# Final mixing of a small language-model tower as 32-row matmuls on four row groups and eight banks, with its additions shared by three engines

**Profiler page.** One profiled execution on the slowest core, in us unless ns is written; L12 is line 12 of the kernel. 1 busy time (PEld: TensorE's weight loads), 2 busy tenths in 40 slices (PEclk: granted clock), 3 DMA queues, 4 the chain that ended last, 5 costly groups with the idle time before them and its releaser, 6 DMA issues.

```text
span 707.9 us, 18160 instructions
## 1 busy us (share of the span) xinstructions
PE 604.6 (85%) x4522; PEld 404.5 (57%) x4523; DVE 527.1 (74%) x2219; ACT 466.9 (66%) x1107; POOL 299.1 (42%) x512
## 2 busy tenths in 40 slices
PE   3879999887996998789699899989629999999948
PEld 2647767665774766567467677767414444444423
DVE  4367888876885887588678888888575777777776
ACT  1338778765784786567478778878816777777700
POOL 5222365553563555356355566554657720000000
PEclk9989999998999999899899999999958999999979
DMA  2453333342333233233324334231035642222107
GB/s 56 144 118 79 82 101 105 83 96 57 96 107 84 74 83 93 57 92 102 90 63 101 79 96 115 60 83 53 31 112 166 165 113 69 67 67 68 36 1 237
DMA packets 109141, 63.39 MB, mean 90 GB/s; under 512 B 14326, under 2 KB 105987, under 8 KB 109083
## 3 DMA queue, kind: packets, MB, share of 16 engines
q1 hardware_dynamic: 100594, 49.61, 27.0%
q0 software_dynamic: 6176, 12.66, 5.8%
q10 hardware_dynamic: 2313, 0.53, 0.3%
HBM read 23.87 MB, written 13.71 MB: 53 GB/s over the span
## 4 chain that ended last, share of the span: by engine, by line
PE 55%; DVE 23%; issue 13%; DMA 2%; SPq 2%; ACT 1%; DVEq 1%; ACTq 1%; POOL 1%
PE ps_score L594 9%; PE ps_turn L594 9%; DVE scored L969 7%; PE ps_turn L1146 7%; PE ps_score L1132 5%; PE ps_val L1169 5%; PE bank_b L1238 4%; PE ps_turn L1154 3%; DVE hres L1053 3%; SPq L674 2%; DVE xn L1061 2%; PE bank_b L1278 2%; DVE row_max L969 2%; PE bank_c L1250 2%; DVE stats L1070 2%
## 5 line engine op out<-in xcount | busy, mean ns | idle before, releaser
L969 DVE CUSTOM_DVE_ANT_0 scored<-ps_score,arena 128x256 f32<-128x256 f32 x512 | 201.0, 414 | 51.7 <-PE ps_score L1132 26.1
L826 ACT ACTIVATE probs<-ps_turn 128x512 f32<-128x512 f32 x256 | 149.9, 603 | 73.3 <-PE ps_turn L1146 54.1
L1146 PE MATMUL ps_turn<-ident,scored 128*128 128x128 f32 x1024 | 156.9, 276 | 0.7 <-ACT probs L826 0.6
L749 POOL DMA_INDIRECT expert_rows<-xn,slot_i x128 | 127.5, 996 | 70.7 <-issue 43.3
L529 DVE TENSOR_TENSOR scored<-scored,probs 128x512 f32 x144 | 99.7, 693 | 44.5 <-ACT probs L447 44.5
L1146 PEld LDWEIGHTS ps_turn<-ident,scored 128*128 128x128 f32 x1024 | 120.6, 143 | 7.5 <-ACT probs L826 1.4
L1132 PE MATMUL ps_score<-arena 96*128 96x256 bf16 x512 | 100.9, 280 | 22.6 <-DVE row_max L969 19.7
L818 ACT ACTIVATE scored<-scored,minus_max 128x256 f32<-128x256 f32 x256 | 115.6, 505 | 0.0
L594 PE MATMUL ps_score<-w1T,probs 128*128 x144 | 73.8, 608 | 0.2 <-ACT probs L441 0.2
L594 PE MATMUL ps_turn<-w1T,probs 128*128 x144 | 72.4, 599 | 0.0
L1132 PEld LDWEIGHTS ps_score<-arena 96*128 96x128 bf16 x512 | 38.3, 99 | 56.9 <-DVE row_max L969 33.2
(11 more groups left out here) (218 smaller groups left out, 1005.2 us busy)
## 6 DMA issues: line engine op xcount, KB each, us to landing
arena<-qk_part SPq DMA_DIRECT2D x384, 64.0 KB
probs<-expert_rows SPq DMA_DIRECT2D x72, 64.0 KB, 1.8
xnT<-expert_rows SPq DMA_DIRECT2D x72, 64.0 KB, 1.8
tok<-in_x SPq DMA_DIRECT2D x32, 128.0 KB, 3.5
w_in<-in_L_ffn_w SPq DMA_DIRECT2D x32, 128.0 KB, 3.3
arena<-in_L_ffn_w POOLq DMA_DIRECT2D x64, 64.0 KB, 2.2
out<-hres SPq DMA_DIRECT2D x16, 256.0 KB, 2.2
expert_rows<-xn,slot_i POOLq DMA_INDIRECT x128
```

Source lines behind the costliest of these rows:

```text
L749: g.indirect_dma_start(expert_rows[0:ZERO_ROW, :], bass.IndirectOffsetOnAxis(slot_i[b.par][:, c:c + 1], 0), xn2[b.par][:, t, :], None).the ...
L826: act.activation(probs[:, h, :], ps_turn[h % 2][:, :], ACT.Exp).then_inc(S["exp_done"], 1)
L969: v.tensor_tensor_reduce(scored[:, b.par, h, t * T:(t + 1) * T], ps_score[h % 2][:, t * T:(t + 1) * T], bias[:, h, u:u + T], 1.0, LOW, ALU ...
L1146: mm = pe.matmul(bank[:, j * T + t * P:j * T + (t + 1) * P], scored[:, b.par, h, t * T + j * P:t * T + (j + 1) * P], ident[:, :], start=(j ...
```

**Starting point.**

| | us |
|---|---|
| time before, median of 3 runs (707.75 to 711.18) | 707.97 |
| the profiled execution's own time | 709.56 |
| its span | 707.9 |
| TensorE busy / VectorE busy / ScalarE busy / GpSimd busy | 604.6 / 527.1 / 466.9 / 299.1 |
| one ScalarE pass from PSUM, 128x512 f32 (L447) | 0.60 |
| a 256 KB store to `out`, from issue to landing | 2.2 |
| granted TensorE clock, mean of the span (share of full speed) | 0.954 |

**Task.**

```python
h = _L0_tok_ref(x, L0_tok_emb_table, L0_tok_conv_w)
h = h + _L0_attn_ref(_layernorm(h, axis=-1), L0_attn_Wq, L0_attn_Wk, L0_attn_Wv, L0_attn_rel_pos_bias)
h = h + _L0_ffn_ref(_layernorm(h, axis=-1), L0_ffn_gate_weight, L0_ffn_w1, L0_ffn_w2)
# in _L0_ffn_ref:
h_mean = h_sum / jnp.maximum(counts, 1)[:, None].astype(h.dtype)
y_mean = jnp.einsum('ef,edf->ed', h_mean, w2)
y_mean = jnp.where((counts > 0)[:, None], y_mean, 0.0)
out = jnp.einsum('tk,tkd->td', routing_w, y_mean[top_idx])
```

**Change tried.** A matmul now takes the gates of two tiles (32 rows, one row group of TensorE) and a block-diagonal `y` of 32 rows per group and 256 columns (`y_pair`, made by one VectorE operation with a new mask). A turn is eight such matmuls, two on each of four row groups, into four banks; two turns hold all eight banks. A unit is a bank: four tiles, two and two that are eight apart. Ten units are added by VectorE as before; six (row 3 of every turn, row 2 of turns 0 and 1) are copied by ScalarE from PSUM to SBUF and added there by GpSimd. Every unit is stored in two halves of 128 KB, in the order of the units.

```diff
 
+MIX_UNITS = [(turn, row) for turn in range(TILES // 16) for row in range(4)]
+
+
+def on_pool(turn, row):
+
+    return row == 3 or (row == 2 and turn < 2)
+
+
 def wait(eng, semaphore, count):
...
         tile_mask = sb("tile_mask", [P, 8])
+        pair_mask = sb("pair_mask", [P, 2])
         vocab_i = sb("vocab_i", [P, 1], I32)
...
         mean_of = w_nat[:, 2, QUAD + 4:QUAD + 4 + E]
-        y_block = gates[:, :, :].rearrange("p (t a) e -> p t (a e)", t=8)
+        y_pair = gates[:, 0:2 * D // E, :].rearrange("p (t a) e -> p t (a e)", t=2)
+        mixed = [probs[:, i, :] for i in range(2)]
 
...
         up_ps = ps_score + ps_turn
+        mix_banks = [up_ps, [ps_val, bank_a, bank_b, bank_c]]
         turn_ps = [bank[:, 0:P] for bank in (bank_a, bank_b, bank_c, ps_val)]
 
         names = """plan_done padded block_turned result_done stored sums_zero gap_exp_done gate_mm gateT_done up_mm summed
         silu_done plan_dve plan_ready plan_mm count_mm gates_done blockT_done spread_mm y_done y_wide_done
-        y_mm y_block_done mix_mm weights_in conv_in bias_t_in bias_in bias_row bias_wide const_pool
+        y_mm y_block_done mix_mm mixed_done result_pool weights_in conv_in bias_t_in bias_in bias_row bias_wide const_pool
         const_dve setup_pe setup_dve table_done block_k_done bias_ps bias_done w2_in zero_row_out
...
 
+        def unit_rows(turn, row):
+
+            tiles = hres[:, 16 * turn:16 * turn + 16, :].rearrange("p (s r i) d -> p r s (i d)", s=2, r=4)
+            return tiles[:, row, :, :]
+
         def finish_sync(sp):
...
             out_v = out.rearrange("b (t p) d -> p (b t) d", p=P)
-            for i in range(TILES // 4):
-                sp.wait_ge(S["result_done"], i + 1)
-                sp.dma_start(out_v[:, 4 * i:4 * i + 4, :], hres[:, 4 * i:4 * i + 4, :]).then_inc(S["stored"], 16)
-            sp.wait_ge(S["stored"], 16 * (TILES // 4))
+            vector_units = pool_units = 0
+            for turn, row in MIX_UNITS:
+                if on_pool(turn, row):
+                    pool_units += 1
+                    sp.wait_ge(S["result_pool"], pool_units)
+                else:
+                    vector_units += 1
+                    sp.wait_ge(S["result_done"], vector_units)
+                for s in range(2):
+                    first = 16 * turn + 8 * s + 2 * row
+                    sp.dma_start(out_v[:, first:first + 2, :], hres[:, first:first + 2, :]).then_inc(S["stored"], 16)
+            sp.wait_ge(S["stored"], 16 * 2 * len(MIX_UNITS))
 
...
                                 source[bass.ds(i, 1), q, :, :].rearrange("a d f -> d a f")).then_inc(S["w2_in"], 16)
+            copies = 0
+            for turn, row in MIX_UNITS:
+                if on_pool(turn, row):
+                    g.wait_ge(S["mixed_done"], copies + 1)
+                    here = unit_rows(turn, row)
+                    g.tensor_tensor(here, here, mixed[copies % 2].rearrange("p (s m) -> p s m", s=2),
+                                    ALU.add).then_inc(S["result_pool"], 1)
+                    copies += 1
 
...
                     S["gateT_done"], 1)
+            copies = 0
+            for i, (turn, row) in enumerate(MIX_UNITS):
+                if on_pool(turn, row):
+                    act.wait_ge(S["mix_mm"], i + 1)
+                    wait(act, S["result_pool"], copies - 1)
+                    act.copy(mixed[copies % 2], mix_banks[turn % 2][row][:, :]).then_inc(S["mixed_done"], 1)
+                    copies += 1
 
...
 
+            link(v.tensor_reduce(pair_mask[:, :], tile_mask[:, :].rearrange("p (a s) -> p s a", s=2), AX.X, ALU.add))
             link(v.tensor_scalar(counts1[:, :], counts[:, :], 1.0, None, ALU.max))
...
             v.wait_ge(S["y_mm"], 1)
-            for half in range(2):
-                tiles = slice(4 * half, 4 * half + 4)
-                v.tensor_tensor(y_block[:, tiles, :], bank_c[:, 0:P].unsqueeze(1).broadcast_to([P, 4, D]),
-                                tile_mask[:, tiles].unsqueeze(2).broadcast_to([P, 4, D]), ALU.mult).then_inc(
-                    S["y_block_done"], 1)
-            for i in range(TILES // 4):
-                v.wait_ge(S["mix_mm"], i + 1)
-                here = hres[:, 4 * i:4 * i + 4, :].rearrange("p t d -> p (t d)")
-                v.tensor_tensor(here, here, up_ps[i % 4][:, :], ALU.add).then_inc(S["result_done"], 1)
+            v.tensor_tensor(y_pair[:, :, :], bank_c[:, 0:P].unsqueeze(1).broadcast_to([P, 2, D]),
+                            pair_mask[:, :].unsqueeze(2).broadcast_to([P, 2, D]), ALU.mult).then_inc(
+                S["y_block_done"], 1)
+            for i, (turn, row) in enumerate(MIX_UNITS):
+                if not on_pool(turn, row):
+                    v.wait_ge(S["mix_mm"], i + 1)
+                    here = unit_rows(turn, row)
+                    v.tensor_tensor(here, here, mix_banks[turn % 2][row][:, :].rearrange("p (s m) -> p s m", s=2),
+                                    ALU.add).then_inc(S["result_done"], 1)
 
...
             pe.wait_ge(S["gateT_done"], 2)
-            for i in range(TILES // 4):
-                if i < 2:
-                    pe.wait_ge(S["y_block_done"], i + 1)
-
-                wait(pe, S["result_done"], i - 3)
-                pe.matmul(up_ps[i % 4][:, :], gateT_all[:, i // 2, :],
-                          y_block[:, 4 * (i % 2):4 * (i % 2) + 4, :].rearrange("p t d -> p (t d)"), start=True,
-                          stop=True).then_inc(S["mix_mm"], 1)
+            pe.wait_ge(S["y_block_done"], 1)
+
+            for turn in range(TILES // 16):
+                before_turn = [u for u in MIX_UNITS if u[0] <= turn - 2]
+                on_vector = sum(not on_pool(*u) for u in before_turn)
+                wait(pe, S["result_done"], on_vector)
+                wait(pe, S["mixed_done"], len(before_turn) - on_vector)
+                for s in range(2):
+                    for row in range(4):
+                        rows = slice(QUAD * row, QUAD * (row + 1))
+                        mm = pe.matmul(mix_banks[turn % 2][row][:, s * T:(s + 1) * T], gateT_all[rows, 2 * turn + s, :],
+                                       y_pair[rows, :, :].rearrange("p t d -> p (t d)"), start=True, stop=True)
+                        if s == 1:
+                            mm.then_inc(S["mix_mm"], 1)
 
```

**After the run.** New time over old: 1.0051, so slower.

The kernel with the change took 712.29 us (median of 9 runs, 711.15 to 713.41), the kernel before 708.25 us (9 runs, 707.71 to 711.18): ratio 1.0051, 95% interval 1.0037 to 1.0065, that is 2.6 to 4.6 us slower. The profiled execution took 713.41 us with a span of 711.7 us.

The account below looks back on a forecast made before the run. The prediction took the tail to be bound by the stores alone, at 310 GB/s. Gains of 0.3 and 0.9 us less 0.1 us of cost made 1.1 us, so it expected 706.9 us, range 705.6 to 708.3.

Parts of the forecast that it names:

- storing in halves saves nothing ... and 16 more transfers and the mask's reduction cost about 0.1 us: Tail stores: the last packet leaves at the same time with halves; extra transfers and mask reduction cost about 0.1 us.
- The 16 DMA engines are busy all the time at 310 GB/s: Tail stores: DMA engines already full with TensorE warm, so 4.19 MB of output needs 13.5 us however early sums are ready.
- the forecast 1.1 us in the tail: Whole gain expected in the tail: 0.3 for an earlier first store, plus 0.9 for a closed hole, minus 0.1.
- the way to a larger gain: Tail stores: if DMA engines can exceed 310 GB/s once stores queue up, up to 3 us more could go.
- The four row groups overlap: Tail matmuls on TensorE: row groups overlap as column groups do, so a four-unit turn costs about two matmuls of 256 columns.
- the 0.3 us of the forecast: Start of the tail: a narrower VectorE operation lets the first store, issued at 691.29, come 0.3 us earlier.
- The stretch of 0.9 us: Tail, behind the first store: DMA engines nearly idle as the second unit is late at half clock; closing it gains 0.9 us.
- ScalarE and GpSimd kept up: Tail additions: with ScalarE (0.60 us) and GpSimd (1.17 us) helping VectorE, four units take about 3 us, under the stores' 3.4 us.

**Why the prediction was wrong.**

The forecast was 706.9 us, a small gain; measured were 712.29 us against 708.25 before. "Tail" is, as above, the last stage: from the VectorE operation that spreads `y` to the end of the span, 20.2 us before and 22.5 us with the change, in one profiled execution of each.

**The step that failed: "storing in halves saves nothing ... and 16 more transfers and the mask's reduction cost about 0.1 us".** The main cause of the outcome is that SyncE, which issues all stores, needs 0.54 us for each, whatever else is ready: 32 stores were issued over 16.7 us, so that only 240 GB/s flowed, while all sums were ready 11.7 us before the end. Three experiments show it. With the changed kernel's stores put back to 16 of 256 KB, the tail fell from 22.5 to 20.7 us (time 709.97 us, ratio 1.0025). The same two kernels with the new mask allocated last, of which more below, had tails of 22.2 us with halves and 18.4 with whole stores, a price of 3.8 us where the sum had 0.1. And halves put alone into the kernel before lengthened its tail from 20.2 to 23.1 us (ratio 1.0053, interval 1.0030 to 1.0075). The transfers themselves were not the limit: with a second engine issuing part of the same halves, 283 GB/s flowed.

The prediction counted packets and bytes and gave the issues no term. A warning stood in the trace of before, in the loads that fill the attention operands, 64 KB each, issued by SyncE back to back (duration of an issue in ns; 12 of them in 7.8 us, 0.65 us each):

```profile
L674 SPq DMA_DIRECT2D arena<-qk_part x12: 589/598/708, 140.1 to 147.2; - x12
```

32 issues at that price are 20.7 us, longer than the 14.4 us over which the kernel before issued its stores. The durations of the stores' own issues would not have warned: 372 ns each in the kernel before, where each came alone, or 11.9 us for 32. On SyncE's time the Trainium skill (DMA: Bandwidth & Descriptors, "Issuing engines are not separate DMA queues") holds that initiating a DMA is usually small beside the DMA itself. Here 0.54 us was small beside the 2.0 us from issue to landing, but not beside the 0.38 us that 128 KB take at 345 GB/s, and this decided.

**"The 16 DMA engines are busy all the time at 310 GB/s", hence 13.5 us for 4.19 MB: mis-sized.** With whole stores and the mask allocated last the same engines moved 345 GB/s at a share of 1.15, so 4.19 MB need 12.2 us. The kernel before was paced by TensorE, for which each addition waited, and which made 256 KB every 0.86 us, that is 305 GB/s:

```profile
698.57 0.69 DVE L556 TENSOR_TENSOR hres<-hres,ps_score 128x512 f32<-128x512 f32 x1 [0.17 <-PE ps_score L627]
...
699.43 0.69 DVE L556 TENSOR_TENSOR hres<-hres,ps_score 128x512 f32<-128x512 f32 x1 [0.17 <-PE ps_score L627]
```

A share of 1.03 did not mean full. A finer view of before, 694 to 707 us in 40 equal slices, had it: peaks near 350 with dips between them, which the means of two microseconds hid.

```profile
GB/s 339 345 90 224 345 248 328 353 227 350 332 249 348 246 334 351 235 345 318 265 347 241 343 347 238 347 296 291 350 232 351 345 235 350 273 309 348 235 347 340
```

So the arithmetic of the change was worth more than the forecast 1.1 us in the tail, 20.2 to 18.4 = 1.8 us, and in time about 0.7 us (707.39 us, ratio 0.9990, interval 0.9980 to 0.9999), once the stores were whole and the mask was last. That the DMA engines might move more than 310 GB/s once stores queue up is what the prediction had named as the way to a larger gain, and it is so. In the tail the change thus adds up to 1.8 us won, 3.8 us lost by the halves and 0.2 us lost by the mask's place: 2.2 us more.

**A cost with no term at all: the new mask's place.** Allocated early, its 8 bytes moved `hres`, the source of the stores, by 32 bytes in every partition. The mask alone in the kernel before cost 2.4 us (ratio 1.0034, interval 1.0019 to 1.0048), of which the tail shows 21.1 - 20.2 = 0.9 us. With whole stores in the changed kernel it costs the tail 20.7 - 18.4 = 2.3 us; in the change as made only about 0.2, because there the issues are the tighter bound.

**What stays open.** The tail explains 2.2 of the measured 2.6 to 4.6 us. The rest lies ahead of it, and its cause is not shown. Two comparisons point to the moved tiles: the change with only the mask allocated last has the ratio 1.0015 instead of 1.0051, and the mask alone costs about 1.5 us more than its tail shows. Others do not. With whole stores, moving the mask gained 2.5 us in time and 2.3 in the tail, which leaves almost nothing for the stages ahead, and the halves alone, with every tile in its old place, also cost 0.9 us more than their tail shows. In the profiled executions the last addition of the attention stage starts at 510.3 to 512.8 us in the four kernels with the mask early and at 508.5 to 510.4 in the four without: up to 4.3 us apart with the same instructions, in ranges that touch. The kernel before with the mask alone has 510.3 there, no later than the kernel before itself.

**What was right.** The four row groups overlap: the first eight matmuls of 256 columns ran from 689.80 to 691.87 us, 2.1 us at half clock (granted clock 0.50), where one after another they would take 6.8 us (an estimate from the kernel before, whose first two additions, one matmul of 512 columns apart at that clock, started at 690.57 and 692.28). The first store went out 692.59 - 689.23 = 3.4 us after the first operation of the tail, before 691.29 - 687.65 = 3.6, the 0.3 us of the forecast. The stretch of 0.9 us behind it in which the DMA engines had stood nearly idle is gone. ScalarE and GpSimd kept up, with 1.27 us for an addition on GpSimd instead of the 1.17 taken from a like tile: all 16 units were summed by 700.0 us, 7.4 us after the first store went out.

**What to carry to other kernels.**

Give every DMA issue a term in the sum, read from issues of the same engine that follow each other without a wait. Divide the size of a transfer by that time, and compare with the rate at which data becomes ready: 128 KB in 0.54 us are 243 GB/s, below the 305 at which the kernel before made its results. Put a new small tile behind the large ones, or look where it moves the source or target of the large transfers. Before calling the DMA engines full, look in fine slices for dips, and see whether the time from issue to landing grows: constant at 2.2 us, as before, it meant that nothing queued.

**What the runs showed of the hardware.**

- In a long row of ready stores SyncE issued one of 128 KB every 0.54 us, with nothing queued behind. Two stores that became ready together went out 0.41 to 0.46 us apart at 128 KB and 0.42 to 0.47 at 256 KB, so twice the bytes cost no more issue time. A long row of 256 KB stores, at 345 GB/s, went 0.66 us apart (15 steps in 9.9 us), held back by a queue: the time to landing grew from 2.2 to 4.0 us.
- 512-byte pieces from a source at byte 104448 of a partition went at 345 GB/s, from byte 104480 at 281 to 286.
- The mean busy share of the DMA engines reads up to 1.15; with stores queueing it read 1.00 at 283 GB/s in one kernel and 1.15 at 345 in another.
- With the change TensorE did almost nothing from 697 us on (0.09 us in the next two), and its granted clock was 1.00 (2.4 GHz) from 697 to 699 and 0.50 (1.2 GHz) from 701 on; the stores did not feel it, with 235 GB/s in the first stretch and 237 to 246 in those from 701 to 710.
